# Diagonal value products on 64 of the array's columns, without cleared probability columns

### What does this kernel compute?

```python
logits = jnp.einsum('bqhd,bkhd->bhqk', q, k) / jnp.sqrt(D)      # D = 64
mask = jnp.tril(jnp.ones((S, S), dtype=jnp.bool_))
probs = jax.nn.softmax(jnp.where(mask, logits, large_negative), axis=-1)
attn = jnp.einsum('bhqk,bkhd->bqhd', probs, v)
out = jnp.einsum('bqhd,hde->bqe', attn, out_w) + out_b
```

### What was edited?

In a half step the value products of the first group of 128 queries are taken last and use only the 64 queries that the exponential wrote: 64 weight columns, with the result on partitions 64 to 127 of PSUM, at column position 64 of the array. The unwritten 64 columns are no longer read, so their clearing on GpSimd and VectorE, TensorE's waits for it, and the clearing of the whole of `ptb` at the start are gone. The number of products is the same.

```diff
             e.memset(bass.AP(vv, D, [[4 * NKB * VC, 128], [VC, 4 * NKB], [D + 1, 2]]), 1.0).then_inc(sem["one_pool"], 1)
-            e.memset(ptb[:, :], 0.0).then_inc(sem["one_pool"], 1)
...
-            def clear(g):
-
-                if g >= 3:
-                    e.wait_ge(sem["av_pe"], g - 2)
-                e.memset(bass.AP(ptb, (g % 3) * 1024 + noff(g) - 64, [[3 * 1024, 128], [512, 2], [1, 64]]),
-                         0.0).then_inc(sem["z_pool"], 1)
-
-            e.wait_ge(sem["one_pool"], 4)
+            e.wait_ge(sem["one_pool"], 3)
...
-                if half(g):
-                    clear(g)
...
             def values(g):
                 p, qb, kb = STEPS[g]
                 e.wait_ge(sem["e_act"], g + 1)
-                if half(g) and p < NP - 1:
-                    e.wait_ge(sem["z_pool"], sum(half(x) for x in range(g + 1)))
-                elif half(g):
-                    e.wait_ge(sem["z_dve"], sum(half(x) for x in range((NP - 1) * 80, g + 1)))
...
-                for h in range(2):
-                    for c in range(noff(g) // 128, 4):
-                        po = (g % 3) * 1024 + h * 512 + c * 128
-                        i = e.matmul(psA[:, h * 512 + c * 65:h * 512 + (c + 1) * 65], ptb[:, po:po + 128],
-                                     vv[:, vo + 65 * h:vo + 65 * (h + 1)], start=(kb == 0 and c == 0),
-                                     stop=(kb == 8 * qb + 2 * c + 1), skip_group_check=True)
+                first = noff(g) // 128
+                whole = [(h, c, 0) for h in range(2) for c in range(first + half(g), 4)]
+                part = [(h, first, 64) for h in range(2)] if half(g) else []
+                for h, c, lo in whole + part:
+                    po = (g % 3) * 1024 + h * 512 + c * 128
+                    i = e.matmul(psA[lo:, h * 512 + c * 65:h * 512 + (c + 1) * 65], ptb[:, po + lo:po + 128],
+                                 vv[:, vo + 65 * h:vo + 65 * (h + 1)], start=(kb == 0 and c == 0),
+                                 stop=(kb == 8 * qb + 2 * c + 1), skip_group_check=True,
+                                 **(dict(tile_position=(0, 64)) if lo else {}))
                 i.then_inc(sem["av_pe"], 1)
...
             for g in range(NSTEP):
                 p, qb, kb = STEPS[g]
-                if half(g) and p == NP - 1:
-
-                    e.wait_ge(sem["av_pe"], g - 2)
-                    e.memset(bass.AP(ptb, (g % 3) * 1024 + noff(g) - 64, [[3 * 1024, 128], [512, 2], [1, 64]]),
-                             0.0).then_inc(sem["z_dve"], 1)
                 while taken < READY[g]:
```

More of the change, by code:

```diff
@@ L285, in build_program @@
         "d_w1 d_w2 d_ob d_xr0 d_xr1 d_xr2 d_b1 d_b2 d_l1 d_l2 d_out0 d_out1 d_out2 "
-        "one_pool s_pe e_act z_pool z_dve av_pe nm_dve fl_pe fe_dve bg_dve dself xb_pool ve_dve rs_pool x1_dve "
+        "one_pool s_pe e_act av_pe nm_dve fl_pe fe_dve bg_dve dself xb_pool ve_dve rs_pool x1_dve "
         "q1_dve t_pe te_act f1_pe b1_dve g_act sq_act q2_dve f2_pe fo_dve ob_pool x2_pool pself").split()
```

### What does the profiler show before the change?

The page is one execution under the profiler, slowest core; times in us unless marked ns, Lnnn a source line. Parts: engine busy times, 40 slices in busy tenths (PEclk is TensorE's granted clock), DMA queues, the critical chain, the costliest instruction groups (busy, mean ns, idle before and its releaser), DMA issues.

```text
span 1419.8 us, 31066 instructions; the slowest of 8 cores (1412.1 to 1419.8 us)
## 1 busy us (share of the span) xinstructions
PE 1266.7 (89%) x10500; PEld 641.3 (45%) x10500; DVE 869.5 (61%) x1237; ACT 781.2 (55%) x1058; POOL 173.0 (12%) x273
## 2 busy tenths in 40 slices
PE   4989999999999999999878946599999999998996
PEld 1444455555555555555434422244444444444442
DVE  1322247666565665746434536788888888888774
ACT  0145767878677787979745603244444444444441
POOL 3000000000000001000033330011111211111111
PEclk9999999999999999999789968799999999999998
DMA  9910236867545445644661170000000000000000
GB/s 144 153 63 1 46 106 178 224 174 228 147 118 141 118 150 134 173 125 138 187 217 60 61 178 15 0 16 15 16 16 15 16 16 16 30 16 16 15 16 30
DMA packets 45969, 125.32 MB, mean 88 GB/s; under 512 B 4736, under 2 KB 21120, under 8 KB 44160
## 3 DMA queue, kind: packets, MB, share of 16 engines
q1 hardware_dynamic: 34272, 101.84, 23.2%
q0 software_dynamic: 11408, 19.40, 9.1%
q10 hardware_dynamic: 144, 2.10, 0.5%
HBM read 125.94 MB, written 16.78 MB: 101 GB/s over the span
## 4 chain that ended last, share of the span: by engine, by line
PE 65%; DVE 14%; issue 8%; DMA 6%; POOL 3%; ACT 2%; DVEq 0%; SPq 0%; POOLq 0%; ACTq 0%
PE pf L497 14%; PE psA L653 12%; PE psS L550 11%; PE pf L507 9%; PE psA L576 8%; PE psS L636 7%; DMA xr<-xq 5%; DVE hp L927 3%; DVE q L972 2%; PE pf L533 2%; POOL st L413 1%; DMA wv_s<-wv 1%; PE pf L618 1%; ACT ptb L694 1%; POOL xr L418 1%
## 5 line engine op out<-in xcount | busy, mean ns | idle before, releaser
L694 ACT ACTIVATE ptb<-psS 128x1024 bf16<-128x1024 f32 (+7 forms) x640 | 546.4, 875 | 227.6 <-PE psS L550 110.2
L576 PEld LDWEIGHTS psA<-vv,ptb 128*128 128x128 bf16 x4352 | 216.2, 99 | 155.3 <-issue 44.0
L653 PE MATMUL psA<-w2s,q2T 128*128 128x512 fp8e4 x1024 | 249.9, 389 | 26.2 <-ACT q2T L706 26.2
L497 PE MATMUL pf<-xT,wkq_s 128*128 128x512 bf16 x768 | 239.1, 392 | 24.8 <-DMA xT<-xt 17.4
L576 PE MATMUL psA<-vv,ptb 128*128 128x65 bf16 x4352 | 242.0, 195 | 17.3 <-DVE an L883 8.8
L550 PE MATMUL psS<-qT,kT 64*128 64x512 bf16 (+7 forms) x1280 | 229.5, 354 | 15.2 <-ACT ptb L694 11.6
L636 PE MATMUL psS<-w1s,q1T 128*128 128x512 fp8e4 x1024 | 230.9, 385 | 2.9 <-ACT q1T L706 2.9
L721 ACT ACTIVATE gt<-hp 128x1024 bf16<-128x1024 f32 x64 | 67.6, 1057 | 167.3 <-DVE hp L927 167.3
L636 PEld LDWEIGHTS psS<-w1s,q1T 128*128 128x128 bf16 x1024 | 100.7, 99 | 123.8 <-issue 9.7
L653 PEld LDWEIGHTS psA<-w2s,q2T 128*128 128x128 bf16 x1024 | 97.0, 100 | 127.9 <-issue 37.0
L507 PE MATMUL pf<-wv_s,xT 128*128 128x512 bf16 x512 | 138.4, 388 | 6.6 <-DVE vv L813 3.7
(11 more groups left out here) (86 smaller groups left out, 1031.4 us busy)
## 6 DMA issues: line engine op xcount, KB each, us to landing
stage<-w1t SPq DMA_DIRECT2D x64, 512.0 KB, 4.8
stage<-w2t SPq DMA_DIRECT2D x64, 512.0 KB, 5.0
xT<-xt POOLq DMA_DIRECT2D x8, 1024.0 KB, 41.1
wspill<-tern SPq DMA_DIRECT2D x64, 128.0 KB, 2.0
xr<-xq SPq DMA_DIRECT2D x16, 512.0 KB, 3.8
out<-xr SPq DMA_DIRECT2D x16, 512.0 KB, 2.6
wkq_s<-wkq POOLq DMA_DIRECT2D x8, 512.0 KB, 7.5
w1s<-wspill SPq DMA_DIRECT2D x4, 1024.0 KB, 17.6
```

Of the source, the lines that this page charges most:

```text
L497: i = e.matmul(bank[:, :], wkq[:, o:o + 128], x, start=(ec == 0), stop=(ec == EC - 1))
L576: i = e.matmul(psA[:, h * 512 + c * 65:h * 512 + (c + 1) * 65], ptb[:, po:po + 128], vv[:, vo + 65 * h:vo + 65 * (h + 1)], start=(kb == 0 ...
L653: r = e.matmul(psA[:, nn * 512:(nn + 1) * 512], q2T[:, cc * 128:(cc + 1) * 128], w2s[:, cc * E + nn * 512:cc * E + (nn + 1) * 512], start= ...
L694: e.activation(bass.AP(ptb, (g % 3) * 1024 + noff(g), [[3 * 1024, 128], [512, 2], [1, w]]), bass.AP(psS[g % 2], noff(g), [[1024, 128], [51 ...
```

### How long did it take before?

| | |
|---|---|
| time, median of 3 runs | 1421.73 us (1421.52 to 1422.74) |
| the profiled execution: its own time, its span | 1421.48 us, 1419.8 us |
| spans of the eight cores | 1412.1 to 1419.8 us |
| TensorE busy | 1266.7 us, 89% of the span |
| VectorE, ScalarE, GpSimd busy | 869.5, 781.2, 173.0 us |
| attention, TensorE busy in 100 us from 200 to 700 us | 94.1 to 97.4 us |
| granted TensorE clock, 100 to 600 us | 1.00 |

### What happened to the run time?

Run time stayed within half a per cent, up by 0.35%.

The changed kernel took 1427.88 us (median of 6 runs, lowest 1425.53), the kernel before 1421.76 us beside it. The ratio is 1.0035, 95% interval 1.002 to 1.005: about 5 us slower. (The median holds two disturbed runs that the ratio leaves out; without them it is 1426.8 us.)

What follows compares the result with a forecast made beforehand. TensorE was taken to set the pace where the change acts. 12.8 + 2.5 - 5 = +10.3 us, cut to +9 because some additions fall in waits, gave 1430.7 us, 8 times in 10 between 1422 and 1441.

Steps and rivals of the forecast that it cites:

- A change of form costs about 0.10 us: On TensorE, each change of the array's shape was put at about 0.09 to 0.11 us, from handovers around the 64-row scores.
- Each of the 128 half steps holds one more change: In half steps, one added change of shape from 128 columns to 64: 128 x 0.10 = 12.8 us more.
- A hidden load that comes into the open: In half steps, the first load behind the change is no longer hidden: 0.02 us each, 2.5 us more.
- 15.3 us for the new products, of which waits take in 1.3: Half steps' added 12.8 and 2.5 us; some fall where TensorE waits anyway, so the sum of +10.3 became +9 us.
- the forecast of +9 us: Whole kernel: predicted net slowdown after a sum of +10.3 us, giving 1430.7 us; slower was given 0.82.
- Whatever is added between TensorE's products: In pairs 1 to 6 TensorE is busy 94 to 97 us of every 100, so additions go into the time.
- The clearing pays 5 us of the 7.4 waited for it: TensorE's 7.4 us of waits for VectorE's clearing go, but it next waits for output projection banks: 5 us gained.
- GpSimd's clearing held nothing back: The clearing on GpSimd caused only 0.2 us of waits in all, so its removal was counted as no gain.
- The strongest way to the other side: Column position costs no shape change, 64-column loads stay hidden, all 7.4 us return: 1414.5 us; faster was given 0.12.

### Why was the prediction right in its direction and high by 3 us?

**The main cause.** The kernel became about 5 us slower (ratio 1.0035) because 117 of a core's 128 half steps hold one more change of TensorE's form, from 128x128 to 128x64. From the start of a full-width value product to that of a 64-column one pass 123 ns, where equal forms take 29 (309 and 216 behind a 512-column product), and the two 64-column products follow each other after 53 ns, not 29. Such a half step is 118 ns longer (458 against 340 ns with 8 products). With the 64-column products alone put in and the clearing kept, the kernel took 1431.41 us against 1420.88, by the ratio 10.4 us more. With the products of the changed kernel placed so that 96 steps change form twice more, it took 17 us more than the changed kernel. With 96 columns of weights, which need no change of form, and no clearing, the handover stayed at 29 ns, and the kernel took 1418.75 us, 3.0 us more than with the clearing alone given up. What the removed clearing gave back, 4.7 us, was less than what the changes of form cost.

**A change of form costs about 0.10 us, read from the scores on 64 rows.** This held: 94 ns for the change of columns (123 against 29) and 98 for one of rows (127 from a value product to the scores). It could be read from the kernel before, since each step there already enters and leaves a 64-row form. The Trainium skill, TensorEngine Tiling (Array Packing), Key Properties, says that a change of tiling mode, though not of tile, drains TensorE; by the handovers (123 against 29 ns) the trace agrees.

**Each of the 128 half steps holds one more change.** This missed for 11 of them. Their two 64-column products stand alone between 64-row products, and there the form changed already: such a product starts 119 ns after the 64-row product that masks the scores, and a full-width one 122.

**A hidden load that comes into the open, 0.02 us a half step.** The size fits by luck: no row gave it, and the 24 ns that were measured stand elsewhere, not at the change but between the two 64-column products, 53 ns and not 29. The Trainium skill, TensorE: Matmul & The Clock Gate, Weight-path perf modes, says that fast weight load is on for 128 weights and not for fewer. By that rule narrow loads would be slower, and in half steps of four to eight products the traces agree: 29 ns between products of 128 weight columns and 43 between those of 96. Behind a 512-column product two of 96 columns were 29 ns apart as well.

**15.3 us for the new products, of which waits take in 1.3.** The direct cost was 117 x 0.118 + 11 x 0.024 = 14.1 us, and 10.4 came into the time with the 64-column products alone. So 3.7 us did not come in, and not 1.3. This is the term that was mis-sized, and with the 11 steps it makes the forecast of +9 us into the measured +5. Whatever is added between TensorE's products was said to go into the time in pairs 1 to 6, and it did so only in part: 8.2 of 10.8 us there. Of the 2.6 us that are missing, 1.7 are shorter waits of TensorE (20.8 us against 22.5). Another 0.9 stand in the granted clock: the length of the stretch times what its clock lacked of full was 0.6 us, and 1.5 before. In pair 7 none of 1.8 us shows: 122.0 us with the 64-column products alone, 122.1 before. There 0.5 us of waits went (18.8 against 19.4), and the clock's lack, taken in the same way, was 12.8 us and not 14.1. Without the clearing the waits took in more. With the 64-column products set apart, one ahead of the full-width ones and one behind, pair 7 holds 4 us more of handovers than with the clearing alone given up. It takes 117.0 us against 117.2, with 3.4 us less waiting.

**The clearing pays 5 us of the 7.4 waited for it.** The size held: with the clearing alone given up (which leaves stale probabilities in the sums, so that only its time counts) the kernel took 1415.88 us against 1420.88, ratio 0.9967 or 4.7 us, and pair 7 alone became 4.9 us shorter. The reason given held in part. TensorE does wait for VectorE elsewhere then, but mainly for the normalised output, 9.1 us and not 5.4 as the mean of the cores, and less for the output projection's banks, 4.2 and not 3.2. In all the waits in pair 7 fell by 2.6 us. Another 1.9 us are a granted clock nearer to full, which the prediction had not counted; the waits alone account for about half of what was forecast.

**GpSimd's clearing held nothing back.** This held for pairs 1 to 6: 507.6 us with it and 507.3 without, though GpSimd worked 25 us less. Pair 0 was 1.7 us shorter with the clearing given up, but 1.3 of this lies before the first exponential, where on core 3 a single clearing of 0.20 us stood. With 96 columns and no clearing pair 0 took 184.4 us, as before.

**The strongest way to the other side: no change of form, loads that stay hidden, all 7.4 us back.** All three fell: the handover took 123 ns and not 29, the second 64-column product came after 53, and 4.7 us came back. (Its time would be 1421.7 - 7.4 = 1414.3 us, not 1414.5.)

**The sum.** 14.1 - 3.7 - 4.7 = +5.7 us, against 5 measured (1.0035 of 1421.76) with an interval of 3 to 7.

**What stays open.** In the four kernels without the clearing the feed-forward took 1.1 to 1.7 us longer, and 0.2 with the 64-column products and the clearing kept. The traces name no cause, and nothing was tried for it. Nor is it shown that the clock's share in pair 7 belongs to the clearing. Its lack there was 14.1 us before and 12.2 with the clearing alone given up, but 12.6 to 13.4 in the other three kernels without the clearing, and 12.8 with the 64-column products and the clearing kept. Why pair 0 began 1.3 us earlier in one kernel is not traced. And no run tells whether the 94 ns belong to the 128x64 form at any column position, since all products in it stand at position 64.

### What carries over to other kernels?

Count the changes of TensorE's form (rows x columns), not the columns saved: here one costs 94 ns, as much as three value products of 65 columns, and narrower weights gave nothing back. Count only those that are added: next to a product that has another form in any case, a further one costs nothing (119 ns against 122). Before replacing work that a second engine does, look at whether the first waits for it: of the 128 clearings only the 16 of pair 7 were worth time, and TensorE was seen waiting for 6 of them on core 3 (7.4 us). Less than that comes back, since TensorE then waits for the same engine elsewhere: 2.6 us less waiting in all. And when cost is added to one engine, go stage by stage and take off what falls where that engine waits; here a quarter of it did not come into the time (3.7 of 14.1 us).

### What did the runs show of the hardware that was not expected?

- Narrow weights are slower than full ones, even where they need no change of form: products that stream 65 columns follow each other after 29 ns with 128 weight columns, 43 with 96 and 53 with 64 (the last in the 128x64 form). Two of 96 columns directly behind a 512-column product are 29 ns apart, two of 64 columns 53 even there.
- A narrow product also hands over later to a product in another form: 143 ns from 96 columns to the 64-row scores, against 127 from 128 columns. A single 64-column product takes 150 ns back to full width, against 123 on the way in, and 151 to the scores, against 130 for the second of a pair.
- A change to the 128x64 form costs nothing more where the product before it is a 64-row one: 119 ns behind a mask product, against 122 for a full-width product in the same place.
- The granted clock is part of such a comparison. With the clearing alone given up, the time times what the clock lacked of full, over the whole kernel, was, as the mean of the cores in the runs behind the ratio, 53.3 us against 56.2 before. In the changed kernel, also without clearing, it was 56.3. What moves it is not shown.
